# Attention of a vision tower: value columns stationary in 32-column tiles, probabilities normalised before they move

### What is the reference?

```python
q = (x @ Wq).reshape(b, t, H, K).transpose(0, 2, 1, 3) * K ** (-0.5)      # H, K, V = 8, 64, 96
k = (x @ Wk).reshape(b, t, H, K).transpose(0, 2, 1, 3)
v = (x @ Wv).reshape(b, t, H, V).transpose(0, 2, 1, 3)
content = jnp.einsum('bhtk,bhsk->bhts', q + r_w_bias[None, :, None, :], k)
...
rel = relative_shift(rel)
attn = jax.nn.softmax(content + rel, axis=-1)
out = jnp.einsum('bhts,bhsv->bhtv', attn, v)
out = out.transpose(0, 2, 1, 3).reshape(b, t, H * V)
return out @ Wo + bo
```

### What does the change do?

The exponentials stay compact (37 columns per head). VectorE forms the row sums, their reciprocals and, times the indicator of the image, one factor per row, head and image; multiplied by these, the exponentials become the normalised probabilities, with zeros where the mask stood. TensorE transposes them, and a plain copy (VectorE for group 0, ScalarE for group 1) brings them to memory. In the product with the values, 32 value columns at a time are stationary and the transposed probabilities of the head move (111 columns); each of 24 such tiles per group is written to a quarter of the partitions, so that the result has the heads' columns on its partitions at once. The order in TensorE's queue changes too: the second group's transposes and product now stand around the second value projection.

```diff
-            def probs_values(g):
-                for j in range(H):
-                    h = head_at(j)
-                    last = pe.matmul(heads(4 - 2 * g, V)[:, j, :],
-                                     pT[:, g, j * G:(j + 1) * G], v_sb[:, g, h * V:(h + 1) * V],
-                                     start=(j % HB == 0), stop=True, skip_group_check=True)
-                last.then_inc(s_op[g], 1)
-
-            def outputs_transposed(g):
-                for c in range(HC):
-                    last = pe.transpose(PS[:, (6, 4)[g] + c // 3, (c % 3) * G:(c % 3 + 1) * G],
-                                        o_sb[:, g, c * 128:(c + 1) * 128], ident[0:G, 0:G])
+            def values_by_head(g, r):
+
+                for n in range(H * V // 32):
+                    j, c, q0 = n // 3, n // 4, 32 * (n % 4)
+                    v0 = head_at(j) * V + 32 * (n % 3)
+                    last = pe.matmul(PS[q0:q0 + 32, 4 + 2 * g + c // 3, (c % 3) * G:(c % 3) * G + r],
+                                     v_sb[0:r, g, v0:v0 + 32], pT[0:r, g, j * G:j * G + r],
+                                     start=(c % 3 == 0), stop=True, skip_group_check=True)
                 last.then_inc(s_otp[g], 1)
...
                 project(1, H * K, 3, s_kp)
-                if before_:
-                    pe.wait_ge(s_p[0], s)
-                    probs_transposed(0)
                 pe.wait_ge(s_qr, s + 1)
...
                 relative(0)
                 if before_:
-                    pe.wait_ge(s_p[1], s)
-                    pe.wait_ge(s_k, s * 2 + 2)
-                    probs_transposed(1)
+                    pe.wait_ge(s_n[0], s)
+                    probs_transposed(0, G)
                 pe.wait_ge(s_q, s + 1)
                 relative(1)
                 if before_:
-                    for g in range(2):
-                        pe.wait_ge(s_pt[g], s)
-                        pe.wait_ge(s_v[g], s)
-                        probs_values(g)
-                    pe.wait_ge(s_o[0], s)
-                    pe.wait_ge(s_re[0], s + 1)
-                    outputs_transposed(0)
+                    pe.wait_ge(s_pt[0], s)
+                    pe.wait_ge(s_v[0], s)
+                    values_by_head(0, G)
...
                 values(0)
                 if before_:
-                    pe.wait_ge(s_o[1], s)
-                    outputs_transposed(1)
-                if not before_:
-                    pe.wait_ge(s_k, 2)
+                    pe.wait_ge(s_n[1], s)
+                    pe.wait_ge(s_re[0], s + 1)
+                    probs_transposed(1, G)
+                    pe.wait_ge(s_v[1], s)
+                pe.wait_ge(s_k, s * 2 + 2)
                 values(1)
+                if before_:
+                    pe.wait_ge(s_pt[1], s)
+                    values_by_head(1, G)
...
-                nc.scalar.activation(
-                    pb[:, g, :].rearrange("p (h i t) -> p h i t", h=H, i=IPG),
-                    bc(sc[:, g, :].rearrange("p (h a t) -> p h a t", h=H, a=1), [G, H, IPG, T]),
-                    ACT.Exp).then_inc(s_p[g], 1)
+                r = T if g and is_step(s, STEPS - 1) else G
+                nc.scalar.activation(sc[0:r, g, :], sc[0:r, g, :], ACT.Exp).then_inc(s_p[g], 1)
+
+            def probs_turned(s, g):
+                act.wait_ge(s_ptp[g], s + 1)
+                nc.scalar.copy(pT[:, g, :].rearrange("p (h t) -> p h t", h=H), heads(4 + 2 * g, G)
+                               ).then_inc(s_pt[g], 1)
...
-            def masked(s):
...
+            def normalised(s, g):
...
+                ch(v.tensor_reduce(rsum[0:r, g, :], e3, AX.X, ALU.add))
+                ch(v.reciprocal(rinv[0:r, g, :], rsum[0:r, g, :]))
...
+                ch(v.tensor_tensor(rown[:, g, :, :], bc(rinv[:, g, :].rearrange("p (h a) -> p h a", a=1), [G, H, IPG]),
+                                   bc(ind[:, :].rearrange("p (a i) -> p a i", a=1), [G, H, IPG]), ALU.mult))
+                v.tensor_tensor(pb[:, g, :].rearrange("p (h i t) -> p h i t", h=H, i=IPG),
+                                bc(sc[:, g, :].rearrange("p (h a t) -> p h a t", h=H, a=1), [G, H, IPG, T]),
+                                bc(rown[:, g, :, :].rearrange("p h (i a) -> p h i a", a=1), [G, H, IPG, T]),
+                                ALU.mult).then_inc(s_n[g], 1)
...
                 if before_:
-                    softmax(s - 1)
+                    scores(s - 1, 0)
+                    shifted(s - 1, 0)
+                    scores(s - 1, 1)
+                    normalised(s - 1, 0)
+                    shifted(s - 1, 1)
+                    probs_turned(s - 1, 0)
+                    normalised(s - 1, 1)
                 keys(s)
                 if before_:
-                    masked(s - 1)
                     outputs_low(s - 1, 0)
```

More of the change, by code:

```diff
@@ L52 @@
 HIGH_BY_DVE = (1, 3)
-N_EARLY, N_CONST, N_QKV, N_AW = 5, 16, 12, 13
+N_EARLY, N_CONST, N_QKV, N_AW = 5, 16, 12, 12
 CHUNKS = NH
@@ L142, in build @@
         wide = early("wide", [128, (NH // 2) * XF])
-        block = early("block", [G, G])
         ind = early("ind", [G, IPG])
@@ L190, in build @@
         pT = piece(G, 2 * H * G).rearrange("p (g n) -> p g n", g=2)
-        o_sb = piece(G, 2 * H * V).rearrange("p (g n) -> p g n", g=2)
+        piece(G, 2 * H * V)
         qw = piece(128, HB * G2).rearrange("p (m n) -> p m n", m=HB)
@@ L244, in build @@
         rinv = early("rinv", [G, 2, H])
+        rown = early("rown", [G, 2, H, IPG])
         logit = early("logit", [G, NG, E])
@@ L384, in build @@
         s_pt = [sem(f"pT_ready{g}") for g in range(2)]
-        s_op = [sem(f"o_psum{g}") for g in range(2)]
-        s_o = [sem(f"o_ready{g}") for g in range(2)]
+        s_n = [sem(f"probs_normalised{g}") for g in range(2)]
         s_otp = [sem(f"oT_psum{g}") for g in range(2)]
@@ L495, in _ @@
             sp.dma_start(clsB[:, 1, :], bc(pos_embedding[0, 0:1, :], [64, D])).then_inc(s_const, 16)
-            sp.dma_start(block[:, :], c_block).then_inc(s_aw, 16)
             sp.dma_start(ind[:, :], c_ind).then_inc(s_aw, 16)
@@ L725, in relative, with probs_transposed @@
                 last.then_inc(s_rp[g], 1)
-            def probs_transposed(g):
+            def probs_transposed(g, r):
                 for j in range(H):
-                    last = pe.transpose(heads(4 - 2 * g, G)[:, j, :], pb[:, g, j * G:(j + 1) * G], ident[0:G, 0:G])
+                    last = pe.transpose(heads(4 + 2 * g, r)[0:r, j, :], pb[0:r, g, j * r:(j + 1) * r],
+                                        ident[0:r, 0:r])
                 last.then_inc(s_ptp[g], 1)
-            def probs_values(g):
-                for j in range(H):
-                    h = head_at(j)
-                    last = pe.matmul(heads(4 - 2 * g, V)[:, j, :],
-                                     pT[:, g, j * G:(j + 1) * G], v_sb[:, g, h * V:(h + 1) * V],
-                                     start=(j % HB == 0), stop=True, skip_group_check=True)
-                last.then_inc(s_op[g], 1)
-            def outputs_transposed(g):
-                for c in range(HC):
-                    last = pe.transpose(PS[:, (6, 4)[g] + c // 3, (c % 3) * G:(c % 3 + 1) * G],
-                                        o_sb[:, g, c * 128:(c + 1) * 128], ident[0:G, 0:G])
+            def values_by_head(g, r):
[5 more added lines that the diff above has]
+                                     start=(c % 3 == 0), stop=True, skip_group_check=True)
                 last.then_inc(s_otp[g], 1)
@@ L860, in step @@
                 if before_:
-                    pe.wait_ge(s_ot[1], s)
+                    pe.wait_ge(s_ot[0], s)
                 content(0)
                 if before_:
-                    pe.wait_ge(s_ot[0], s)
+                    pe.wait_ge(s_ot[1], s)
                 else:
@@ L875, in last_step @@
                 gate(s - 1)
[L876 to L902, removed]
+                pe.wait_ge(s_n[0], s + 1)
+                probs_transposed(0, G)
+                pe.wait_ge(s_n[1], s + 1)
+                probs_transposed(1, T)
+                for g, r in ((0, G), (1, T)):
+                    pe.wait_ge(s_pt[g], s + 1)
+                    pe.wait_ge(s_v[g], s + 1)
+                    values_by_head(g, r)
                 pe.wait_ge(s_ot[0], s + 1)
@@ L1119, in outputs @@
                 nc.scalar.copy(oTh[:, g, :].rearrange("p (a n) -> p a n", a=2),
-                               PS[:, (6, 4)[g]:(8, 6)[g], 0:3 * G]).then_inc(s_oth[g], 1)
+                               PS[:, 4 + 2 * g:6 + 2 * g, 0:3 * G]).then_inc(s_oth[g], 1)
             def values(s, g):
@@ L1152, in last_step @@
                 probs(s, 0)
-                act.wait_ge(s_sh[1], s + 1)
-                nc.scalar.activation(pb[0:T, 1, :].rearrange("p (h i t) -> p h i t", h=H, i=IPG)[:, :, 0, :],
-                                     sc[0:T, 1, :].rearrange("p (h t) -> p h t", h=H), ACT.Exp).then_inc(s_p[1], 1)
+                probs(s, 1)
                 outputs(s, 0)
@@ L1158, in last_step @@
```

(83 more changed lines are left out.)

### Where does the old version spend its time?

One profiled execution on the slowest core, in us unless ns is written; L12 is line 12 of the kernel. 1 busy time (PEld: TensorE's weight loads), 2 busy tenths in 40 slices (PEclk: granted clock), 3 DMA queues, 4 the chain that ended last, 5 costly groups with the idle time before them and its releaser, 6 DMA issues.

```text
span 607.8 us, 12453 instructions
## 1 busy us (share of the span) xinstructions
PE 540.1 (89%) x4258; PEld 502.9 (83%) x4258; DVE 439.7 (72%) x1028; ACT 263.1 (43%) x429; POOL 220.4 (36%) x209
## 2 busy tenths in 40 slices
PE   2999787999999999999999787767999999999982
PEld 2999687999989989999899673446899999999982
DVE  7889856577687776776877757654777777877753
ACT  1222443244342542443425106505585595585560
POOL 0266410202112012021020105017688788777464
PEclk9999697899999999999999867869999999999997
DMA  8798535111201202112012008404466466357160
GB/s 206 175 223 245 143 70 137 24 36 17 51 17 34 51 0 51 34 17 51 18 33 51 2 21 220 136 7 116 122 154 165 102 135 151 95 126 154 19 170 31
DMA packets 62009, 54.97 MB, mean 90 GB/s; under 512 B 29204, under 2 KB 52564, under 8 KB 61182
## 3 DMA queue, kind: packets, MB, share of 16 engines
q1 hardware_dynamic: 52830, 46.04, 29.8%
q0 software_dynamic: 9152, 8.59, 8.3%
HBM read 39.32 MB, written 18.27 MB: 95 GB/s over the span
## 4 chain that ended last, share of the span: by engine, by line
PE 48%; ACT 14%; DVE 13%; issue 9%; SPq 5%; DMA 4%; POOL 3%; DVEq 2%; POOLq 1%; ACTq 0%
PE PS L1059 7%; PE PS L758 7%; PE PS L735 6%; PE PS L714 5%; ACT wide L1106 4%; PE PS L1057 4%; ACT hTh L1250 3%; PE PS L742 2%; PE PS L749 2%; PE PS L751 2%; PE PS L750 2%; DVE hTl L1757 2%; PE PS L722 2%; PE PS L729 2%; DVEq L1309 2%
## 5 line engine op out<-in xcount | busy, mean ns | idle before, releaser
L1832 POOL TENSOR_TENSOR rs<-ve,nhalf 111x1 f32<-111x1 f32 (+2 forms) x40 | 26.1, 653 | 272.0 <-DVE ve L1400 189.6
L1966 POOL DMA_INDIRECT running_sums<-ye,gid x42 | 74.5, 1774 | 31.3 <-DVE ye L1781 22.1
L1059 PE MATMUL PS<-w2hl,hTh 128*128 128x384 f32 (+1 forms) x288 | 82.6, 357 | 0.0
L1057 PE MATMUL PS<-w2hl,hTl 128*128 128x192 f32 (+1 forms) x288 | 73.4, 255 | 3.7 <-DVE hTl L1757 3.7
L1940 POOL DMA_INDIRECT xe<-routed_rows,gid x48 | 52.9, 1101 | 42.1 <-DVE gid L1722 27.2
L1057 PEld LDWEIGHTS PS<-w2hl,hTl 128*128 128x128 f32 (+1 forms) x288 | 53.7, 187 | 5.8 <-issue 5.2
L1034 PE MATMUL PS<-xeT,w1h 128*128 128x370 f32 x252 | 56.0, 330 | 0.0
L1059 PEld LDWEIGHTS PS<-w2hl,hTh 128*128 128x128 f32 (+1 forms) x288 | 53.0, 184 | 0.5
L1757 DVE TENSOR_TENSOR hTl<-hf,hTh 128x740 fp32r<-128x740 f32 x42 | 39.0, 928 | 19.4 <-ACT hTh L1250 18.4
L714 PE MATMUL PS<-xT,wh 128*128 128x222 f32 x264 | 47.3, 290 | 4.9 <-DVE xT L1414 4.9
L1034 PEld LDWEIGHTS PS<-xeT,w1h 128*128 128x128 f32 x252 | 44.2, 188 | 0.0
(11 more groups left out here) (258 smaller groups left out, 1321.5 us busy)
## 6 DMA issues: line engine op xcount, KB each, us to landing
wide<-x SPq DMA_DIRECT2D x24, 288.0 KB, 9.2
w1r<-L_ffn_W SPq DMA_DIRECT2D x16, 384.0 KB, 4.9
rel_scores<-wide SPq DMA_DIRECT2D x66, 73.0 KB
w2r<-L_ffn_W SPq DMA_DIRECT2D x8, 576.0 KB, 4.4
w1r<-L_ffn_W SPq DMA_DIRECT2D x16, 192.0 KB, 4.6
wide<-rel_scores SPq DMA_DIRECT2D x22, 111.0 KB, 2.3
out<-running_sums SPq DMA_DIRECT2D x1, 1776.0 KB, 7.5
h_tokens<-narrow SPq DMA_DIRECT2D x24, 72.0 KB, 2.5
```

Source lines behind the costliest of these rows:

```text
L1057: pe.matmul(PS[0:n, bank, 0:D], hTl[:, c, at], w2hl[:, c, 0, :], start=(c == 0), stop=False, skip_group_check=True)
L1059: last = pe.matmul(PS[0:n, bank, 0:2 * D], hTh[:, c, at], both(w2hl[:, c, :, :]), start=False, stop=(c == HC - 1), skip_group_check=True)
L1966: p_.indirect_dma_start(sums, at, ye[0:r, e % 2, n, :], None, bounds_check=B * T + NT * 128 - 1, oob_is_err=True, compute_op=ALU.add).then ...
```

### What were the times without the change?

| | |
|---|---|
| median of 3 runs | 610.34 us (608.87 to 610.34) |
| profiled execution, span | 607.8 us |
| TensorE matmul busy | 540.1 us (89%) |
| TensorE weight load busy | 502.9 us (83%) |
| VectorE busy | 439.7 us (72%) |
| ScalarE busy | 263.1 us (43%) |
| GpSimd busy | 220.4 us (36%) |
| granted TensorE clock between 130 and 340 us | 1.00 |

### Faster or slower?

The kernel now needs 2.9% less time.

The changed kernel takes 592.13 us (median of 4 runs, 591.15 to 594.30) against 610.34 us before: a ratio of 0.9705, with a 95% interval of 0.9686 to 0.9725, so 3% faster. The profiled execution's span fell from 607.8 to 589.3 us, by 18.5 us.

A forecast was written before the change was run, and what follows sets the result against it. TensorE was taken to bound the loop; removed work, new pieces and an exposed 8.2 us chain made a step 24.8 us, 0.5 us more, or 5 us over ten steps: 615 us, range 601 to 634.

The forecast's parts named there:

- TensorE sets the pace of the loop: Attention loop: a step from one query projection to the next takes 24.3 us, nearly all of it TensorE.
- A piece of 32 stationary columns costs 37 ns, 3.6 us a step: New product with the values: 96 pieces a step at 37 ns, estimated between 28 and 57, add 3.6 us.
- the forecast's own other case: New product's pieces: four tiles truly overlap at 28 ns, 2.7 us a step; step 23.9 us, kernel 606 us.
- The work taken away: TensorE, each step: the old product (3.29 us) and two groups of output transposes (2 x 0.57 us) go, 4.43 us.
- What follows the product is a chain of 8.2 us, which the value projection no longer hides: Second group's result to next query projection: copy, remainder, rows, GpSimd's bias, residual and operands remain, 8.2 us after the projection.
- the sum: One loop step: 24.31 - 8.63 - 4.43 + 1.74 + 3.6 + 8.2 = 24.8 us, 0.5 us more than before.
- Ten equal steps: Attention loop: ten steps each lengthen by 0.5 us, 5 us in all.
- The last step breaks even: Last step, outside the loop, where latency rules: about no change in time.

### Why was the prediction wrong?

The main cause of the gain: on a step that TensorE bounds, the product with the values and the output transposes, 4.20 us of TensorE's queue, became 2.57 us, because four column tiles run at once, at 27 ns a piece on average: four pieces start within 30 ns and the next four 94 to 100 ns later, while the old product's pieces start 97 to 98 ns behind one another. With the same pieces ordered one column tile after another, so that few of them overlap, a piece took 76 ns and the kernel 638.5 us; with two in turn 43 ns and 606.5 us; with four 27 ns and 592.1 us, against 610.3 us before the change. The step in the loop followed the price of the pieces one to one (27.60, 24.48 and 22.92 us, against 24.31 before).

Point by point:

- *TensorE sets the pace of the loop.* Right. The step lost 1.39 us and so did TensorE's busy time (23.48 to 22.09 us); its idle time stayed at 0.83 us.
- *A piece of 32 stationary columns costs 37 ns, 3.6 us a step.* Mis-sized. It is 27 ns, 2.6 us a step, 1.0 us less than forecast. The estimate was anchored between the content product's 57 ns, where two 64-row tiles alternate, and half of it; the measured price lies at the bottom of that range, where the forecast's own other case (four tiles truly overlap at 28 ns) had put it. All of the cheapness is overlap: a narrow piece with no partner starts 94 to 100 ns behind the one before, the old product's 97 to 98 ns. The work taken away was also a little smaller than forecast, 4.20 us in place of 4.43. The Trainium skill, "TensorE: Matmul & The Clock Gate", section "Measured speedup vs the span model", gives 2.38 times for three column tiles of 512 moving columns. No run here has three in turn; two (a pair every 94 to 100 ns) gave about 2 times and four about 4 times, on either side of it.
- *What follows the product is a chain of 8.2 us, which the value projection no longer hides.* This step failed. Before the change 8.63 us lay between the second group's output transposes and the next query projection, and the value projection was 1.74 us of them. The forecast took off only 0.40 us, which is what VectorE waited for TensorE ahead of one residual, and called the other 8.2 us a chain outside TensorE. But TensorE itself was busy for 8.10 of the 8.63 us: they are its own queue. So the sum, which also has the 1.74 us as a term, counted most of the projection twice. After the change the stretch from the end of the second product to the next projection is 209.47 - 202.28 = 7.2 us, not 8.2, and TensorE is busy for 6.66 us of it. GpSimd's bias, which the forecast put into the chain, does not hold up the residual either. Before, the profile names it as what ended 1.37 us of idle time ahead of the first residual, but the bias that had just ended belongs to a later step, and what the residual needed was the output product on TensorE. After the change the first residual starts at 204.52 us, ahead of the bias at 204.82. With the product moved ahead of the projection, so that the projection would hide the chain, the step grew by 1.10 us, about the 1.08 us that TensorE then waited for its operand, and the kernel took 601.9 us. TensorE's idle time in the stretch was 0.53 us in all three kernels. There was nothing to hide.
- *Ten equal steps.* Incomplete. The first of them runs partly at 1.2 GHz: there the old product took 6.21 us, and that step ends 4.0 us earlier after the change, against 1.4 us saved in each later one. That the half clock makes the difference is read from the two traces; it was not tried by a run.
- *The last step breaks even.* Nearly: it saved 0.9 us.

The two misses add up. 1.0 us for the pieces and 1.0 us for the chain, less the 0.2 us by which the work taken away was smaller, make 1.8 us a step; the forecast of 24.8 us missed the measured 22.9 by 1.9. Either alone would have turned the sign: with 2.6 us for the pieces, the forecast step is 23.8 us, and with 7.2 us for the chain also 23.8 us, both below the 24.3 us of before. Even the forecast's best case (28 ns a piece, 606 us) was too slow, for it kept the chain. The 1.2 us that the part behind the attention got shorter lie outside the change. There, in the chain of waits, the wait for the gathered rows is 3.86 us before and 2.70 us after; why was not tried.

### What carries over to other kernels?

A product that needs transposes behind it may be turned round, with the operand that has to end on the partitions stationary, if its pieces can go to different column tiles in turn; the order of the pieces alone was worth 46 us here, and with most of the overlap gone the changed kernel was 28 us slower than the one before. Before a stretch is called a chain beside the engine that sets the pace, count how long that engine is busy in it (here 8.10 of 8.63 us); the 0.40 us that another engine waits for it does not tell that. A releaser in a row was here the last signal that arrived, not the one that was needed: before a chain is built on it, look in the code which count the wait asks for. A forecast for a loop should price its first passes apart when the granted clock differs there.

### What did the runs show of the hardware that was not expected?

At the full clock, pieces with 111 rows, 32 stationary and 111 moving columns (half of a 32-bit product each) cost on average 76 ns with one column tile after another, 43 ns with two and 27 ns with four in turn. By the starts, one piece with no partner, a pair in two column tiles and a set of four in four column tiles each take about the same 94 to 100 ns; 76 and 43 ns are below 97 and 97/2 ns because pieces also overlap where one column tile, or pair, follows another. The Trainium skill, "TensorEngine Tiling (Array Packing)", section "Key Properties", says that different tiles can load weights and multiply in parallel; the three runs agree, with those prices.
